# Spreading two score vectors through device memory instead of TensorE in a graph-attention block

## The edit

The rows of f2 are made by one transpose of an [128, 8] tile, copied by ScalarE, written to device memory and read back into `f2_bc` on all partitions by two broadcast transfers; g goes the same way in two rows. The masked scores carry their row maximum as a 129th column. f1 and the leaky slope are applied by ScalarE with Prelu, and the shift is that last column, negated. VectorE instead of GpSimd multiplies by the inverse sums, scales by gamma and adds the residual; VectorE instead of ScalarE normalizes x, and the second normalization is folded into its last two instructions. `wh` has three buffers, `wh2` two. The order of jobs of every engine is written anew, from the first projection of a pair to its last feed-forward product over two more periods; the matmuls that only kept TensorE busy at the start are gone.

```diff
+    f2_dram = nc.dram_tensor("f2_dram", [2 * H, N], F32, kind="Internal").ap()
+    g_dram = nc.dram_tensor("g_dram", [2, N], F32, kind="Internal").ap()
...
-        wh = sb("wh", [2, 2, WC])
-        f2_cols = sb("f2_cols", [2, P], F32R)
-        f2_rows = sb("f2_rows", [2 * N], F32R)
-        masked = sb("masked", [2, H, N])
-        score = sb("score", [2, H, N])
+        wh = sb("wh", [3, 2, WC])
+        f2_cols = sb("f2_cols", [2, H])
+        f2_rows = sb("f2_rows", [N])
+        f2_bc = sb("f2_bc", [2, H, N])
+        masked = sb("masked", [2, H, N + 1])
+        score = sb("score", [2, H, N + 1])
...
 (SyncE)
+            def spread_f2(p, b):
+                if later(p, 1):
+                    sp.wait_ge(masked_set, count(2, p - 1, b + 1))
+                sp.wait_ge(f2_stored, count(16, p, 16))
+                sp.dma_start(f2_bc[:, b, :, :].rearrange("p h n -> p (h n)"),
+                             f2_dram[b * H:(b + 1) * H, :].rearrange("(u h) n -> u (h n)", u=1).to_broadcast([P, H * N])).then_inc(f2_in[b], 16)
+            def spread_g(p):
+                if later(p, 1):
+                    sp.wait_ge(masked2_set, count(1, p - 1, 1))
+                sp.wait_ge(g_stored, count(16, p, 16))
+                sp.dma_start(g_bc[:, :, :].rearrange("p b n -> p (b n)"),
+                             g_dram.rearrange("(u b) n -> u (b n)", u=1).to_broadcast([P, 2 * N])).then_inc(g_in, 16)
...
 (TensorE)
-            def rows_of_f2(p):
-                for b in range(2):
-                    last = pe.matmul(sc_bank0[:, b * N:(b + 1) * N], f2_cols[:, b, :], ident_r[:, :],
-                                     start=True, stop=True)
-            def spread_f2(p):
-                for h in range(H):
-                    last = pe.matmul(sc_ps[:, h // 2, (h % 2) * 2 * N:(h % 2 + 1) * 2 * N], head_rows[:, h, :],
-                                     f2_rows[:, :], start=True, stop=True)
+            def transpose_f2(p):
+                pe.transpose(f2_t, f2_cols[:, :, :].rearrange("p b h -> p (b h)"), ident[:, :]).then_inc(f2_rows_done, 1)
+            def transpose_g(p):
+                pe.transpose(g_t, wh2[:, p % 2, :, O + 1], ident[:, :]).then_inc(g_rows_done, 1)
...
 (ScalarE)
+            def leaky_scores(p, b):
+                act.wait_ge(masked_set, count(2, p, b + 1))
+                for h in range(H):
+                    last = act.activation(score[:, b, h, :], masked[:, b, h, :], ACT.Prelu,
+                                          bias=wh[:, p % 3, b, F1 + h:F1 + h + 1], alpha=ALPHA)
+                last.then_inc(score_set, 1)
+            def put_f2(p):
+                if later(p, 1):
+                    for b in range(2):
+                        act.wait_ge(f2_in[b], count(16, p - 1, 16))
+                act.wait_ge(f2_rows_set, count(1, p, 1))
+                act.dma_start(f2_dram, f2_rows[0:2 * H, :]).then_inc(f2_stored, 16)
...
 (VectorE)
+            def normalize1(p):
+                for b in range(2):
+                    last = dve.tensor_scalar(hn[:, b, :], x_sb[:, p % 2, b, :], mv1[:, b, 0:1], rstd1[:, b:b + 1],
+                                             ALU.subtract, ALU.mult)
-                s = score[:, b, :, :].rearrange("p h m -> p (h m)")
-                dve.scalar_tensor_tensor(masked[:, b, :, :].rearrange("p h m -> p (h m)"), s, ALPHA, s,
-                                         ALU.mult, ALU.max).then_inc(leaky_set, 1)
+                dve.tensor_scalar(nshift[:, b, :], score[:, b, :, N], -1.0, None, ALU.mult).then_inc(nshift_set, 1)
+            def normalize_prob(p, b):
+                dve.tensor_tensor(prob[:, b, :, :], prob[:, b, :, :],
+                                  pinv[:, b, :].rearrange("p (h m) -> p h m", m=1).to_broadcast([P, H, N]),
+                                  ALU.mult).then_inc(prob_set, 1)
+            def scale_gamma(p):
+                    last = dve.scalar_tensor_tensor(yg[:, b, :], y2[:, b, :], mv2[:, b, 0:1], gamma_b[:, :],
+                                                    ALU.subtract, ALU.mult)
+            def add_up(p):
+                    last = dve.scalar_tensor_tensor(out_sb[:, b, :], yg[:, b, :], rstd2[:, b:b + 1], xrb[:, b, :],
+                                                    ALU.mult, ALU.add)
```

More of the change, by code:

```diff
@@ L129, in gat_block @@
         hc_lo = sb("hc_lo", [2, HC, N], F32R)
[L130 to L136, removed]
+        wh2 = sb("wh2", [2, 2, WO])
+        g_rows = sb("g_rows", [N])
+        g_bc = sb("g_bc", [2, N])
+        masked2 = sb("masked2", [2, N + 1])
+        score2 = sb("score2", [2, N + 1])
         nshift2 = sb("nshift2", [2])
@@ L294, in exists, with loaded, follows, periods @@
         def exists(p):
-            return 0 <= p < PAIRS if isinstance(p, int) else True
+            return 0 <= p < PAIRS
         def later(p, first):
-            return p >= first if isinstance(p, int) else True
-        def follows(p):
-            return exists(p) and later(p, 1)
+            return p >= first
         def count(per_pair, p, k):
             return p * per_pair + k
[L310 to L317, removed]
+        def loaded(p):
+            return (p // 2 + 1) * 16
+        def follows(p):
+            return exists(p) and p >= 1
+        def periods(period):
+            for i in range(-4, PAIRS + 7):
+                period(i)
         block = ctx.enter_context(nc.Block())
@@ L354, in _, with load_x, load_residual, store @@
-            periods(sp, period)
+            def load_x(p):
+                if later(p, 2):
+                    sp.wait_ge(hn_set, count(1, p - 2, 1))
+                sp.dma_start(x_sb[:, p % 2, :, :], x_pairs[p]).then_inc(x_in[p % 2], 16)
+            def load_residual(p):
+                if later(p, 2):
+                    sp.wait_ge(xrb_set, count(1, p - 2, 1))
+                sp.dma_start(xr[:, p % 2, :, :], x_pairs[p]).then_inc(xr_in[p % 2], 16)
+            def store(p):
+                sp.wait_ge(out_set, count(1, p, 1))
+                sp.dma_start(out_pairs[p], out_sb[:, :, :]).then_inc(stored, 16)
@@ L355, in _ @@
+            def period(i):
+                if exists(i - 1):
+                    spread_f2(i - 1, 1)
+                if exists(i - 6):
+                    store(i - 6)
+                if exists(i - 4):
+                    spread_g(i - 4)
+                if exists(i - 3):
+                    load_residual(i - 3)
+                if follows(i + 3):
+                    load_x(i + 3)
+                if exists(i):
+                    spread_f2(i, 0)
+            periods(period)
             sp.wait_ge(stored, count(16, PAIRS, 0))
@@ L387, in project @@
                     pe.wait_ge(hT_lo_set, count(1, p, 1))
-                if isinstance(p, int) and p == 0 and b == 0:
+                if p == 0 and b == 0:
                     pe.wait_ge(wh_hi_set, g + 1)
@@ L456, in project_out @@
                     pe.wait_ge(woa_lo_set, 1)
[L457 to L460, removed]
+                if b == 1 or later(p, 1):
+                    pe.wait_ge(wh2_set, count(2, p, b))
                 product(mix[:, 0:WO],
@@ L464, in project_out @@
                         lo_ready=lambda: pe.wait_ge(hc_lo_set, count(2, p, b + 1))).then_inc(wo_done, 1)
[L466 to L481, removed]
             def transpose_prob2(p):
                 pe.wait_ge(exp2_set, count(1, p, 1))
-                pe.wait_ge(masked2_set, count(1, p, 1))
+                pe.wait_ge(probT_set, count(2, min(p + 2, PAIRS - 1), 1))
                 for b in range(2):
-                    last = pe.transpose(mix[:, b * N:(b + 1) * N], prob2[:, b, :], ident[:, :])
+                    last = pe.transpose(probT2_ps[:, b * N:(b + 1) * N], prob2[:, b, :], ident[:, :])
                 last.then_inc(probT2_done, 1)
@@ L513, in feed_forward1 @@
                 pe.wait_ge(oT_lo_set, count(1, p, 1))
-                if isinstance(p, int) and p == 0:
+                if p == 0:
                     pe.wait_ge(w12_hi_set, 1)
@@ L540, in spread_a @@
                               start=True, stop=True).then_inc(a_spread, 1)
-            def keep_busy(times):
-                for _ in range(times):
-                    pe.matmul(ffn[:, 0:N], ones[:, :], ones[:, :], start=True, stop=True)
             pe.wait_ge(ones_set, 1)
-            keep_busy(5)
             pe.wait_ge(a_in, 16)
-            spread_a(range(0, H))
+            spread_a(range(0, 2))
             pe.wait_ge(ident_set, 1)
             transpose_h(0)
-            keep_busy(5)
@@ new lines, in period @@
+            def period(i):
+                if exists(i + 1):
+                    project(i + 1, 1, 0)
+                if exists(i - 1):
+                    attend(i - 1, 0)
+                if exists(i - 4):
+                    feed_forward2(i - 4)
+                if exists(i + 1):
+                    project(i + 1, 1, 1)
+                    project(i + 1, 1, 2)
+                if exists(i - 2):
+                    project_out(i - 2, 0)
```

(201 more changed lines are left out.)

448 lines of the change are left out of this document (107 added, 341 removed).

## What the kernel has to compute

```python
def _gat_heads(x, adj, W, a):          # x: [B,N,F], W: [H,F,O], a: [H,2O]
    Wh = einsum('bnf,hfo->bhno', x, W)
    f1 = einsum('bhno,ho->bhn', Wh, a[:, :O])
    f2 = einsum('bhno,ho->bhn', Wh, a[:, O:])
    e = f1[:, :, :, None] + f2[:, :, None, :]
    e = where(e > 0, e, 0.01 * e)
    e = where(adj > 0, e, -1e9)
    return einsum('bhnm,bhmo->bhno', softmax(e, axis=-1), Wh)

h = relu(layernorm(x))
h = elu(_gat_heads(h, adj, W_heads, a_heads))           # 4 heads, joined to [B,N,1024]
out = elu(_gat_heads(h, adj, W_out[None], a_out[None])[:, 0])
y = relu(out @ w1 + b1) @ w2 + b2 + out
result = x + layernorm(y) * gamma + beta
```

## Baseline

| What | Value |
|---|---|
| time, median of 3 runs | 763.77 us (763.37 to 765.34) |
| the profiled execution, its time | 764.53 us |
| its span in the trace | 762.7 us |
| TensorE busy | 724.1 us, 95% |
| VectorE busy | 613.1 us, 80% |
| ScalarE busy | 561.8 us, 74% |
| GpSimd busy | 457.0 us, 60% |
| TensorE in the chain that ended last | 91% |
| granted TensorE clock, mean | 0.973 |
| ScalarE table loads | 1, of 1.283 us |

### Profiler output for the unedited kernel

One profiled execution on the slowest core, in us unless ns is written; L12 is line 12 of the kernel. 1 busy time (PEld: TensorE's weight loads), 2 busy tenths in 40 slices (PEclk: granted clock), 3 DMA queues, 4 the chain that ended last, 5 costly groups with the idle time before them and its releaser, 6 DMA issues.

```text
span 762.7 us, 16874 instructions
## 1 busy us (share of the span) xinstructions
PE 724.1 (95%) x5500; PEld 705.6 (93%) x5500; DVE 613.1 (80%) x1931; ACT 561.8 (74%) x1510; POOL 457.0 (60%) x593
## 2 busy tenths in 40 slices
PE   9589999999999999999999999999999999999753
PEld 6489999999999999999999999999999999999742
DVE  5668888888888888888888888888888888887641
ACT  4357887778778877787787777777877787777521
POOL 5433666765666667656666676566666765665535
PEclk9799999999999999999999999999999999999975
DMA  6000001111110011111100111111001111100000
GB/s 218 28 29 2 21 23 43 43 42 43 42 44 22 22 43 43 43 43 43 42 18 26 43 42 44 42 43 42 17 27 43 43 43 43 42 29 18 12 29 28
DMA packets 29833, 29.61 MB, mean 39 GB/s; under 512 B 1969, under 2 KB 29617, under 8 KB 29745
## 3 DMA queue, kind: packets, MB, share of 16 engines
q1 hardware_dynamic: 29746, 28.52, 12.0%
HBM read 20.13 MB, written 8.39 MB: 37 GB/s over the span
## 4 chain that ended last, share of the span: by engine, by line
PE 91%; DVE 3%; ACT 2%; issue 2%; POOL 2%; POOLq 0%; DVEq 0%; ACTq 0%
PE at_ps L446 15%; PE mix_ps L369 8%; PE mix_ps L364 8%; PE wh_ps L364 8%; PE mix_ps L365 8%; PE wh_ps L365 7%; PE wh_ps L369 7%; PE ffn_ps L364 4%; PE ffn_ps L365 4%; PE ffn_ps L369 4%; PE ffn_ps L497 4%; PE sc_ps L435 4%; PE wh_ps L379 2%; PE sc_ps L424 2%; PE ffn_ps L506 2%
## 5 line engine op out<-in xcount | busy, mean ns | idle before, releaser
L364 PE MATMUL wh_ps<-wh_hi,hT_hi 128*128 128x344 f32 x384 | 135.9, 356 | 5.5 <-issue 4.9
L364 PE MATMUL mix_ps<-wo_hi,hc_hi 128*128 128x258 f32 x512 | 130.3, 291 | 0.8 <-ACT wh L710 0.8
L1109 POOL TENSOR_TENSOR prob<-prob,pinv 128x512 f32<-128x512 f32 x64 | 66.5, 1040 | 105.3 <-DVE pinv L859 105.3
L446 PE MATMUL at_ps<-probT,wh 128*128 128x128 f32 x1024 | 125.9, 276 | 2.6 <-DVE y L869 1.5
L365 PE MATMUL mix_ps<-wo_lo,hc_hi 128*128 128x258 f32 x512 | 126.1, 283 | 0.0
L446 PEld LDWEIGHTS at_ps<-probT,wh 128*128 128x128 f32 x1024 | 119.2, 192 | 5.6 <-issue 2.2
L365 PE MATMUL wh_ps<-wh_lo,hT_hi 128*128 128x344 f32 x384 | 123.0, 323 | 0.0
L655 ACT ACTIVATE prob<-masked,nshift 128x128 f32<-128x128 f32 x256 | 99.7, 392 | 20.9 <-DVE masked L854 20.8
L1142 POOL TENSOR_TENSOR yg<-yn,gamma_b 128x512 f32<-128x512 f32 x32 | 41.5, 1298 | 120.0 <-ACT yn L626 120.0
L364 PEld LDWEIGHTS mix_ps<-wo_hi,hc_hi 128*128 128x128 f32 x512 | 97.1, 190 | 1.2 <-ACT hc_hi L691 1.2
L365 PEld LDWEIGHTS mix_ps<-wo_lo,hc_hi 128*128 128x128 f32 x512 | 96.8, 189 | 0.0
(11 more groups left out here) (123 smaller groups left out, 1928.2 us busy)
## 6 DMA issues: line engine op xcount, KB each, us to landing
x_sb<-in_x SPq DMA_DIRECT2D x32, 256.0 KB, 3.0
xr<-in_x SPq DMA_DIRECT2D x32, 256.0 KB, 3.1
out<-out_sb SPq DMA_DIRECT2D x32, 256.0 KB, 2.2
wh_raw<-in_L_gnn_W_heads SPq DMA_DIRECT2D x2, 512.0 KB, 4.9
wo_raw<-in_L_gnn_W_out SPq DMA_DIRECT2D x1, 1024.0 KB, 7.4
w_raw<-in_L_gnn_w SPq DMA_DIRECT2D x2, 256.0 KB, 6.7
a_out_b<-in_L_gnn_a_out SPq DMA_DIRECT2D x1, 256.0 KB, 8.2
b_b<-in_L_gnn_b SPq DMA_DIRECT2D x1, 128.0 KB, 6.1
```

The lines of the kernel that those rows point to most:

```text
L364: pe.matmul(dst, w_hi[c], m_hi[c], start=(c == 0), stop=False)
L446: last = pe.matmul(at_v[:, c * N:(c + 1) * N], wh[:, par, b, c * P:(c + 1) * P], probT[:, b, c // 2, :], start=True, stop=True)
L1109: pool.tensor_tensor(prob[:, b, :, :], prob[:, b, :, :], pinv[:, b, :].rearrange("p (h m) -> p h m", m=1).to_broadcast([P, H, N]), ALU.mul ...
```

## Measured

Slower: a run takes 0.87% more time than it did.

The kernel got slower, by 0.9%. The changed kernel takes 770.7 us (median of 4 runs, 769.92 to 771.47) against 763.69 us before (4 runs, 763.37 to 765.34), a ratio of 1.0087 with a 95% interval of 1.007 to 1.0105. The profiled execution has a span of 769.6 us against 762.7.

What follows compares the result with a forecast made beforehand. The prediction took TensorE to bound the kernel, at 21.8 us a pair. From 763.8 us it took 26 us for 32 pairs and added 8 us at the ends, about 745 us, range 728 to 768.

Steps and rivals of the forecast that it cites:

- TensorE bounds the kernel, and nine matmuls a pair are worth about 1.1 us: TensorE, busy all 320 us from 80 to 400: nine matmuls fewer a pair save about 1.1 us, net 0.8 to 0.85.
- Two transposes come in their place, about 0.13 us each at the same spacing: On TensorE, each pair: two transposes replace the nine matmuls of f2 and g, at about 0.13 us each.
- The other engines fit under TensorE: Per pair, under 21.0 us: ScalarE at most 19.7, VectorE about even from 18.7, GpSimd nearly free.
- The way to end slower that was named: On ScalarE: four 1.28 us table loads a pair, making 24.8 us a pair, kernel about 860; slower overall had 0.17.
- I put 8 us on the ends: Filling and draining: 8 us more, from device-memory round trips (four transfers of about 3 us) and two more stages in flight.

## Review

### Why the prediction was wrong

The forecast was a gain of 19 us, to about 745 us; the kernel went from 763.7 to 770.7 us. That is 0.9% longer, less than the 2% below which a time is called the same; "same" had been given 5% and "slower" 17%. Of the 25 us between the forecast sum and the measured time, 16 are missing in the middle (10 us won instead of 26) and 9 at the ends (17 us lost instead of 8).

**The main cause.** The work that TensorE was spared is real, but the f2 transpose was placed so that TensorE waits for ScalarE's copy of its result. In the middle of the kernel the small transpose cost 0.71 us until the next instruction, as much as the six matmuls that it replaced (0.73 us), though without the wait it takes 0.11. With its result in a PSUM bank that is not written again for about 8 us, and the copies on ScalarE in the other order, a pair of batches took 20.85 us instead of 21.48, and the kernel 750.57 us: 20.1 us less than with the waits, and 1.7% faster than before the change. Another bank alone gave 11.1 us, since a second wait, for ScalarE's copy of the second projection's first half, had been hidden behind the first. Beside that the filling and draining at the two ends of the kernel grew by 17 us, and the two together turned the gain into a loss.

**TensorE bounds the kernel, and nine matmuls a pair are worth about 1.1 us: right, as far as the middle shows.** With both waits taken away a pair took 0.95 us less than before, a little over the 0.8 to 0.85 forecast, and TensorE was busy for all 320 us from 80 to 400.

**"Two transposes come in their place, about 0.13 us each at the same spacing": this step failed.** The price was taken from the distance between matmuls that wait for nothing. The changed kernel has a wait there: the next instructions of TensorE, the transposes of the probabilities of the second batch, wait for `f2_rows_set`, the copy by ScalarE. So the term was 0.71 us for f2 and 0.03 for g instead of 0.26 for both, and the gain in the middle 0.32 us a pair, 10 us instead of 26.

**The other engines fit under TensorE: right in their busy time.** In the changed kernel ScalarE was busy for 265.9 of 320 us, 17.8 us a pair (at most 19.7 was said), VectorE for 268.1, 18.0 us a pair (about 18.7 was said). What cost time was not how much ScalarE had to do, but when it made two copies. A Prelu of 129 columns took 409 ns beside the Exp's 392. The way to end slower that was named, a table load at each change between Prelu and Exp, did not come: there is one table load of 1.283 us in the whole span, as before.

**"I put 8 us on the ends": wrong in size, and in the first of its two reasons.** The ends grew by 17.1 us. The first reason was the latency of the way through device memory. With spreads that wait for no store the kernel took 771.5 us, so the store ahead of each spread is not it. The second was that two more stages are in flight, and no share of the 8 us was worked out for it. Part of what the ends cost is shown: in the fill the transposed activations were copied by ScalarE behind an f2 copy, a store and an exponential pass, an order meant for the full pipeline; moving only that copy forward, in three periods, gave 6.1 us, about 1 of which can come from the two series of runs. In the drain TensorE waited 18.9 us for VectorE in the feed-forward part, against 9.1 before. That this and the rest come from the two periods by which the pipeline is deeper is argued from the traces; no run took a period out again, so the cause of the remaining 11 us stays open. Restoring the wait that kept GpSimd off VectorE's cast at the start changed nothing (771.0 us), nor did restoring five of the ten matmuls that kept TensorE busy there (770.8 us in the median).

### What to carry to other kernels

When work is taken off the bounding engine, price what takes its place up to the next instruction of that engine, with every wait that the diff puts there: a small result that another engine has to copy belongs in a bank that is not wanted again for longer than that copy takes. After one wait is gone, look at the order of the copies on the other engine, as a second one may end just behind it. Give the ends of a deeper pipeline a price of their own, and check the orders written for the full pipeline, job by job, in the first periods: one copy moved forward was worth 6.1 us here.

### What the runs showed of the hardware

A tiny VectorE instruction can be held up until a GpSimd instruction ends: a float32 cast of 16 columns from SBUF took 3.67 us and ended 0.03 us after a GpSimd subtraction of 2048 columns (14.21 to 18.38 us), and 0.17 us when GpSimd was made to wait. By the Trainium skill's page "SBUF — State Buffer", section "SBUF: two separate sides", GpSimd and some VectorE forms share a pair of ports that one of them holds for a whole instruction; these rows agree.

At the start TensorE's granted clock differed between executions. From 30 to 34 us it was 0.68 in the traced execution of the changed kernel. It was 1.00, the full level of 2.4 GHz, in that of the kernel with five matmuls more at the front, but also in that of the kernel in which only the bank of the f2 transpose was another. In all three it was 0.50, the level of 1.2 GHz, after TensorE had waited about 3 us for ScalarE near 40 us. The two executions with 1.00 took 767.93 and 756.32 us, and the others of the same kernels 770.40 to 771.66 and 758.30 to 762.35 us. A single trace of a start should not be taken for the effect of a change there.

The transfers that spread f2 (256 KB each to 128 partitions) landed in 4.1 us in the median. The traffic over the span went from 37 to 65 GB/s, and TensorE waited for none of these transfers.
